# Gathers on GpSimd paced by marks of TensorE's progress in a recommendation tower

## What was changed

Every gather gets a wait of its own on a semaphore that TensorE raises, or that stands for its progress. The position of a gather is counted in steps: the 32 gathers of step s are spread evenly over the stretch from s - 1.5 to s - 0.5. A step's parts (look-ups, turned groups, Gram batches, layers) have fixed costs by which each part's end is put at a share of the step; step -1 is the 16 first look-ups. A gather waits for the last part that ends at or before its position. The first 17 gathers have no mark. The waits for the buffers stay.

```diff
--- before.py
+++ after.py
@@ -1,4 +1,6 @@
 from contextlib import ExitStack
+
+import math
 
 import numpy as np
 
@@ -55,6 +57,8 @@
 assert [u for units in TURN_UNITS + GRAM_UNITS for u in units] == list(range(UNITS))
 assert len(GRAM_UNITS) == SLOTS
 READY_MADE = 3
+LEAD = 0.5
+CHUNK_COST, TURN_COST, GRAM_COST, LAYER_COST, LAST_COST = 16, 60, 130, 350, 90
 LOW_BEHIND = [6 + 4 * n for n in range((UNITS + 1) // 2)]
 assert READY_MADE < RING and READY_MADE <= UNITS
 SP_MOVES = 10
@@ -215,6 +219,35 @@
         def table_rows(u, flat):
             return flat[:, 0:SPAN[u] * DIM].rearrange("p (c d) -> p c d", d=DIM)
 
+        def pe_marks(s):
+
+            if s < 0:
+                return [(lookup_ready, u + 1, (u + 1) / UNITS) for u in range(UNITS)]
+            marks = []
+            for g in range(GROUPS):
+                marks += [(lookup_ready, UNITS * (s + 1) + u + 1, CHUNK_COST * SPAN[u]) for u in TURN_UNITS[g]]
+                marks.append((turned, GROUPS * s + g + 1, TURN_COST))
+            for k in range(SLOTS):
+                marks += [(lookup_ready, UNITS * (s + 1) + u + 1, CHUNK_COST * SPAN[u]) for u in GRAM_UNITS[k]]
+                if s and k in LAYER1_BEFORE:
+                    marks.append((layer1_ready, 2 * (s - 1) + LAYER1_BEFORE.index(k) + 1, LAYER_COST))
+                if s and k == LAYER2_BEFORE:
+                    marks.append((layer2_ready, s, LAYER_COST))
+                if s and k == LAYER3_BEFORE:
+                    marks.append((layer3_ready, s, LAST_COST))
+                if k in GRAM_IN_SLOT:
+                    marks.append((gram_ready, GRAM_BATCHES * s + k + 1, GRAM_COST))
+            done = np.cumsum([mark[2] for mark in marks])
+            return [(semaphore, value, end / done[-1]) for (semaphore, value, _), end in zip(marks, done)]
+
+        def mark_at(where):
+
+            s = math.floor(where)
+            passed = [(semaphore, value) for semaphore, value, end in pe_marks(s) if end <= where - s]
+            if passed:
+                return passed[-1]
+            return pe_marks(s - 1)[-1][:2] if s >= 0 else None
+
         @block.sync
         def _(sp):
             sp.dma_start(index[:, 0], ids_v[0]).then_inc(first_index_loaded, 16)
@@ -276,6 +309,10 @@
                     if s >= 2 and (slot == begin or slot % GROUP_F == 0):
                         pool.wait_ge(turned_drained, EMPTY + GROUPS * (s - 2) + slot // GROUP_F + 1)
                     for t in range(TILES):
+                        where = s - 1 - LEAD + (TILES * (slot - begin) + t) / (TILES * (FIELDS - begin))
+                        mark = mark_at(where) if where > -1 else None
+                        if mark:
+                            pool.wait_ge(*mark)
                         nc.gpsimd.indirect_dma_start(
                             rows[:, s % 2, slot - UNITS, t, :], None, tables[f][:, :],
                             bass.IndirectOffsetOnAxis(index[:, s, t, f:f + 1], 0),
```

## What the kernel has to compute

```python
e = jnp.stack([tbl_0[ids[:, 0]], ..., tbl_31[ids[:, 31]]], axis=1)      # (2048, 32, 64)
gram = jnp.einsum('bnd,bmd->bnm', e, e)
rows, cols = jnp.triu_indices(32, k=1)
z = gram[:, rows, cols]                                                  # (2048, 496)
h = jnp.concatenate([z, dense_ctx], axis=1)                              # (2048, 512)
h = jnp.maximum(h @ W_top1 + b_top1, 0.0)                                # 512 -> 512
h = jnp.maximum(h @ W_top2 + b_top2, 0.0)                                # 512 -> 256
y = h @ W_top3                                                           # 256 -> 1
```

## The kernel as it stood

| | |
|---|---|
| time, median of three runs | 684.07 us (682.99 to 684.35) |
| the profiled execution: time, span | 685.23 us, 683.4 us |
| TensorE busy | 435.2 us (64%), 5388 products |
| VectorE, ScalarE, GpSimd busy | 286.2, 162.1, 264.4 us |
| mean granted clock of TensorE | 0.793 |
| all gathers (L279) | 256, mean 981 ns, 251.1 us |

### Profiler output for the unedited kernel

How to read it: one execution, slowest core, us unless ns; L and a number is a source line. 1 busy time by engine, 2 the same in 40 slices (tenths; PEclk the granted TensorE clock), 3 DMA queues, 4 the chain that set the end, 5 groups by cost and what they waited for, 6 DMA issues and landing times.

```text
span 683.4 us, 13052 instructions
## 1 busy us (share of the span) xinstructions
PE 435.2 (64%) x5388; PEld 383.4 (56%) x5388; DVE 286.2 (42%) x1205; ACT 162.1 (24%) x311; POOL 264.4 (39%) x274
## 2 busy tenths in 40 slices
PE   5677417218912699316992169921798218999987
PEld 4666206108911599206892068820788208899875
DVE  5999205106810457104571064710637115386120
ACT  4564003003400124002240022400224002253221
POOL 6888763760176102770027700376003760000010
PEclk9999658558965699656996579955799557999999
DMA  4462210110131012110121101211012110100010
GB/s 117 141 191 63 43 25 12 27 24 2 37 87 23 10 27 74 26 27 5 30 73 28 25 5 32 72 25 27 2 33 73 25 25 3 32 2 12 24 33 2
DMA packets 21402, 26.43 MB, mean 39 GB/s; under 512 B 9825, under 2 KB 14145, under 8 KB 20465
## 3 DMA queue, kind: packets, MB, share of 16 engines
q1 hardware_dynamic: 12816, 16.93, 7.5%
q0 software_dynamic: 8384, 8.60, 7.3%
q10 hardware_dynamic: 144, 0.07, 0.0%
HBM read 21.30 MB, written 0.07 MB: 31 GB/s over the span
## 4 chain that ended last, share of the span: by engine, by line
PE 54%; issue 31%; POOL 7%; another core or an unknown queue 3%; SPq 1%; ACT 1%; DMA 1%; DVE 0%; POOLq 0%; DVEq 0%
PE turn_ps L346 27%; PE gram_ps L363 9%; PE mlp_ps L375 7%; POOL rows L279 6%; PE mlp_ps L317 4%; PE mlp_ps L385 4%; PE mlp_ps L320 2%; POOL split_sb L270 1%; PE mlp_ps L392 1%; SPq L209 1%; PE gram_ps L399 1%; ACT parts L482 0%; ACT emb_t L459 0%; SPq L246 0%
## 5 line engine op out<-in xcount | busy, mean ns | idle before, releaser
L279 POOL DMA_INDIRECT rows<-tbl,index x256 | 251.1, 981 | 299.5 <-ACT emb_t L459 220.9
L591 DVE TENSOR_SCALAR onehot<-place,codes_sb 125x256 bf16<-125x256 f16 x1136 | 243.3, 294 | 254.0 <-remote 227.9
L346 PE MATMUL turn_ps<-split_sb,onehot 125*128 125x192 bf16 x2272 | 233.0, 261 | 68.1 <-issue 36.2
L346 PEld LDWEIGHTS turn_ps<-split_sb,onehot 125*128 125x128 bf16 x2272 | 204.2, 104 | 81.5 <-issue 40.3
L363 PE MATMUL gram_ps<-emb_t 64*64 64x64 f32 x2048 | 64.2, 237 | 147.0 <-issue 146.3
L363 PEld LDWEIGHTS gram_ps<-emb_t 64*64 64x64 f32 x2048 | 51.9, 148 | 164.8 <-issue 164.8
L482 ACT CAST parts<-turn_ps 128x384 bf16<-128x384 f32 x128 | 61.1, 478 | 349.7 <-remote 214.4
L375 PE MATMUL mlp_ps<-pairs,w_sb 128*128 128x256 f32 x256 | 56.9, 380 | 1.0 <-DMA pairs<-dense 1.0
L375 PEld LDWEIGHTS mlp_ps<-pairs,w_sb 128*128 128x128 f32 x256 | 48.0, 190 | 7.8 <-DMA pairs<-dense 1.5
L459 ACT COPY emb_t<-mlp_ps 128x512 f32<-128x512 f32 x58 | 34.0, 586 | 63.1 <-remote 44.1
L576 DVE COPY_PREDICATED folded<-second_sb,gram_ps 128x512 f32<-128x512 int32 x32 | 23.1, 721 | 50.1 <-ACT folded L475 50.1
(11 more groups left out here) (39 smaller groups left out, 116.6 us busy)
## 6 DMA issues: line engine op xcount, KB each, us to landing
place<-ids_scratch SPq DMA_DIRECT2D x6, 1000.0 KB
rows<-tbl,index POOLq DMA_INDIRECT x256
pairs<-folded SPq DMA_DIRECT2D x122, 32.0 KB, 1.8
emb_t<-tbl SPq DMA_DIRECT2D x8, 250.0 KB
folded<-tbl SPq DMA_DIRECT2D x5, 312.5 KB
w_sb<-w SPq DMA_DIRECT2D x1, 1024.0 KB
y_room<-tbl SPq DMA_DIRECT2D x2, 312.5 KB
w_sb<-w SPq DMA_DIRECT2D x1, 512.0 KB
```

Of the source, the lines that this page charges most:

```text
L279: nc.gpsimd.indirect_dma_start(rows[:, s % 2, slot - UNITS, t, :], None, tables[f][:, :], bass.IndirectOffsetOnAxis(index[:, s, t, f:f + 1 ...
L346: last = nc.tensor.matmul(turn_ps[:, n % 2].rearrange("p k b -> p (k b)")[:, t * PARTS * DIM:(t + 1) * PARTS * DIM], onehot[:, n % RING, c ...
L591: last = nc.vector.tensor_scalar(onehot[:, n % RING, c, :], place[:, parity, u, :], codes_sb[:, CODE_AT[SPAN[u]] + c:CODE_AT[SPAN[u]] + c ...
```

## Timing with the edit

| | before | after |
|---|---|---|
| time, median of four runs each | 683.53 us (681.53 to 684.35) | 501.12 us (498.86 to 502.84) |
| span of the profiled execution | 683.4 us | 501.0 us |
| TensorE busy | 435.2 us (64%) | 423.3 us (84%) |
| mean granted clock of TensorE | 0.793 | 0.956 |
| GpSimd: all gathers | 256, mean 981 ns | 256, mean 1019 ns |

A forecast was written before the change was run, and what follows sets the result against it. It took TensorE to be bound by crawling during dense gather bursts, not by arithmetic. 684 less 7 x 35 us is about 440; with 10, 12 and about 3 us in each of six steps coming back, 480 us, range 450 to 530.

The forecast's parts named there:

- That density is the harm, and not a gather as such: Bursts of 32 gathers, 1.25 to 1.29 us apart, hold TensorE back; at 1.6 us per gather a look-up took 1.49 us.
- That the tie to TensorE's progress lets a crawl end: Once TensorE crawls, the marks stop, the gathers stop with them, and the crawl ends after a few microseconds.
- The rival, that a crawl spread over the step feeds on itself: Each gather slows TensorE whatever its spacing; time stays or ends near 700 us; slower as a whole got 0.04.
- That rows still land in time: Gathered rows land half a step before use, so TensorE gets no new wait on data.
- That one burst loses 35 us: Each of seven bursts, two in step 0 and one in each of steps 1 to 5, costs TensorE 35 us.
- the 4 us of work: Work that TensorE was said to get done within the 39 us of crawl in each burst.
- the prediction had 440: Time without the bursts' losses: 684 less 7 x 35 us, about 440 us.
- That 40 us of this come back: Losses that remain: 10 us before step 0, 12 in step 0, about 3 in each of six later steps.
- 22 had been put: Around step 0: 10 us for gathers free at once before it, 12 us for too dense gathers in it.
- 3 had been put: In each of six later steps, about 3 us lost to gathers bunching at the marks.

## Afterwards

### Why the prediction was right, and which sizes were off

The prediction was 480 us (450 to 530); the kernel took 501.12. Its mechanism, the density of the gathers, held, and two of its sizes were wrong in opposite directions.

The main cause, shown: gathers that follow each other every 1.25 us hold TensorE mostly to single products with gaps of 1 to 2.5 us (the crawl), and spread out to 1.7 us or more they don't. In the kernel before, steps with a burst of 32 gathers took 84.4 us and a step without one 44.1. With each gather tied to a mark of TensorE's progress, steps 1 to 5 take 55.1. With only the first gather of each step held and the rest dense, the kernel took 703.6 us; with no marks but a fixed pause on GpSimd that set the gathers mostly 1.7 to 1.9 us apart, 496.9; with half that pause (1.44 us apart), 664.6. The idle time ahead of the Gram products was 147.0 us before, 84.6 with gathers 1.44 us apart, 23.1 with the marks and 10.1 with the even 1.7 to 1.9.

- That density is the harm, and not a gather as such: right. The prediction took it from the start of the kernel, where gathers come 1.6 us apart on average and a look-up runs unhindered beside them. That stretch alone couldn't show it: its gathers go four at a time, 1.25 to 1.6 us apart, with 2.35 us to the next four, and a dense burst needed 2 to 6 us to bring the crawl on. The fixed pause shows it.
- That the tie to TensorE's progress lets a crawl end: it did around the begin of step 0, where 15 gathers went out in a row. The last of them ended at 83.0 us, the next gather waited for its mark, and from 85.4 TensorE issued without pauses again, its granted clock still 0.50 until 89.0. But the gain doesn't need the tie, as the kernel with the fixed pause shows. The rival, that a crawl spread over the step feeds on itself, didn't come about.
- That rows still land in time: right. TensorE waited for no gathered row in the kernel after.
- That one burst loses 35 us: too little. A step's undisturbed time was put at 50 us and is 44.1, so a burst cost some 40. What was wrong there is the 4 us of work that the prediction put into the 39 us of crawl: the 16 look-up products and 17 Gram products in it take some 1.8 us at the undisturbed pace, an estimate from 16 in 1.49 us and 64 in 1.16. Behind the crawl, at a granted clock of 0.50, the next look-up of 40 products took 5.66 us instead of 3.47, which the prediction left out. With a start of 69 us, 33 for a step 0 without its 11 us of dense layers, six steps of 44.1 and a rest of 42, the undisturbed sum is 409 us by estimate, where the prediction had 440.
- That 40 us of this come back: the term that was mis-sized most. 92 do (501 less 409). Step 0 took 64.6 us, 32 over its undisturbed time, where 22 had been put. Each of steps 1 to 5 lost 11 us, where 3 had been put. The two errors, 31 us too little gained and 52 us too little given back, have opposite signs; that the sum is only 21 us off is luck.

Where the 11 us are, by the timelines of step 2 after and of step 6 before: the turned groups with their look-ups take 13.7 us in both; from there to the dense layers it is 26.8 us against 17.3; the layers and what follows 15.0 against 13.1. So 9.5 us lie around the Gram batches. There 64 products stand in 1.16 us when nothing disturbs them, and they took 2.1 to 3.5 us beside gathers, 6.3 us more for the four. A pause of 1.3 us stood ahead of one look-up, and another of 40 products took 5.13 us instead of 3.47 where the granted clock had fallen to 0.50 behind such pauses. The other look-ups, with 16 products in 1.49 us, ran at full pace beside the same gathers. The prediction costed the crawl by time alone and didn't ask which of the step's parts issue the most instructions. The marks also let several gathers go at 1.25 us, where one part passes several positions at once; with the even pause of 1.7 us or more the batches took 1.2 to 2.3 us. That spacing has a price of its own: 32 gathers 1.7 us apart take 54 us, and an undisturbed step 44.1. So at that spacing the gathers bound the step, and with the fixed pause TensorE waited 39 us for rows. To come down to 44.1, 32 gathers would have to be 1.38 us apart, closer than the 1.44 that still brought the crawl.

What stays open is through what gathers hold TensorE. It isn't the bytes: with half of the rows in each gather the kernel took 689.1 us, about as long as before (685.5). It isn't GpSimd being busy: with the fixed pause it was busy nearly throughout. It isn't DMA bandwidth: the engines were busy 14% of the time in the crawl. That it is the supply of TensorE's instructions would fit that the densest parts suffer first, and that TensorE runs on for 2 to 6 us into a burst before it stops, but no run separates it.

One form of it the trace of the kernel before speaks against, that blocks of instructions came late. On an instruction queue of the profile 43 packets moved 0.70 MB, 16 KiB each, one for some 250 of TensorE's products and weight loads in the mean. One started at 274.15 us and took 1.2 us, and the next started at 320.91. Between them TensorE took 245 products and weight loads, 174 of them from 313.92 us on, where the crawl had ended. So as far as the packets show, it had instructions at hand all through the crawl and didn't get on with them. The Trainium skill's page "Runtime: NRT & Kernel Launch", section "Instruction fetch mechanics", says that engines refill their instructions through a DMA queue of their own in blocks of 16 KiB; the 43 packets agree on the block.

### What to carry to other kernels

When an engine idles and the profile names nothing that it waits for, look at what another engine issues at that time, and compare with a stretch where it issues less often. An off-path engine that runs ahead in bursts can cost more than its work: spread it over the step, by marks or by a pause, before making it faster, and size the pause by a measured pace, since 1.44 us gained 3% here and 1.7 to 1.9 us gained 27%. To price what is left, take the clean time of a step from one that has none of the disturbance in it, and ask which of its parts have the most instructions in a microsecond.

### What the runs showed of the hardware

- A gather of 128 rows of 256 bytes mostly holds GpSimd for 0.94 us, and the next follows 1.25 us after its start; one of 64 rows holds it for 0.90 us, and the next follows after 1.21. Both, back to back, brought TensorE down to mostly one product in 0.7 to 2.8 us, with single pauses of 4.6 us and more, mostly beginning 2 to 6 us into the burst and ending about 5 us behind its last gather (2 to 7).
- In that crawl the granted clock was 0.50, the lower of its two levels (1.2 of 2.4 GHz), against 1.00 in the same stretch after. The look-up of 40 products that came behind such a pause took up to 5.68 us instead of 3.47.
- Memsets on GpSimd slowed VectorE: with 544 columns behind each gather its one-hot instruction took 493 ns in the mean, 316 with 256 columns, and 294 in the kernel before; the page of the long pause:

```profile
L597 DVE TENSOR_SCALAR onehot<-place,codes_sb 125x256 bf16<-125x256 f16 x1136 | 336.4, 493 | 15.1 <-issue 7.2
L291 POOL MEMSET idle<- 128x544 f32 x221 | 134.2, 607 | 0.1
```

  The Trainium skill's page "GPSIMD Engine Reference", section "Key points", says that GpSimd shares its interfaces to the on-chip memory with VectorE, with contention for some of VectorE's instructions; the 493 against 294 ns agree with that. A pause made by waiting, as in the change, doesn't have this cost: its one-hot instructions took 302 ns.
